# A decoder block on one core: score, key and value products of rounded parts, a turned router product, a new order of the stages and a deeper last stage

## The chip, the core and the metric

The kernel runs on one core of a Trainium2 chip. A core has TensorE (PE, matrix products), VectorE (DVE), ScalarE (ACT), GpSimd (POOL) and SyncE (SP), which here only issues DMAs. The engines run their own instruction streams in order and wait for each other through semaphores. The metric is the device time of one execution in microseconds (us).

## The reference

The input `x` is 32 sequences of 256 rows of 256 numbers, the context 32 sequences of 120 rows. Everything is float32:

```python
x = _layernorm(x + self_attention(x))          # 8 heads of 32; w_qkv, b_qkv, w_proj, b_proj
x = _layernorm(x + cross_attention(x, ctx))    # 4 heads of 64; Wq, Wkv, Wo; mask (all ones)
x = _layernorm(x + ffn(x))
# ffn: probs = softmax(x @ router_w.T) over 8 experts, the best 2 of them by weight;
#      out = sum of weight * (relu(x @ w1[e]) @ w2[e]) over those two
```

## The kernel before

**Stage A, attention and routing.** Two sequences make a pair; there are 16 pairs. The work of one pair is cut into some 40 named stages per engine (`qk`: queries and keys, `s`: scores, `z`: transposed scores, `pv`: weighted values, `proj`, `x1_T`, `kx`, `vx`, `qx`, `sx`, `zx`, `pvx`, `wo` for the cross attention, `x2_T`, `logits`, `rank`, `send` for the router). `PE_ORDER`, `ACT_ORDER`, `DVE_ORDER`, `POOL_ORDER` and `SP_ORDER` (L69 to L98) are tables written out by hand: an entry `(lag, name, arg)` puts a stage into pass n for pair n - lag, so that one pass works on several pairs at once. `passes` (L397) writes the first passes out, then loops, then writes the last ones out. Engines follow their table strictly; nothing reorders them.

**Banks.** PSUM has 8 banks. Four (`SC0`) hold `qk`, `s` and `z`, one `pv`, and three go round all other stages in the order of `PE_ORDER` (`place_uses`). A stage on TensorE waits until its bank has been read out by ACT or DVE.

**Scores.** A unit `s` (L601) or `z` (L627) is one sequence and four heads of 32: for each half of the rows, four matmuls on four 32-row groups of the array, one for each head and bank. `qkT` is plain float32, and the trace shows two matmul records for each such product. `z` first adds a bias with four `pick` matmuls (L636) of rounded type (fp32r), which have one record each. ACT takes the exponentials of `s` in place (L902), each after DVE's maximum (L1088).

**Products of rounded parts.** `split_mm` (L564) is how the projections are done already: both factors are split into a head of type fp32r (ACT, rounding on writing) and the rest (DVE, subtraction), and three of the four products are added in PSUM:

```python
for c in range(C):
    for a, b in ((0, 0), (0, 1), (1, 0)):
        mm = pe.matmul(dst, lhs(a, c), rhs(b, c), ...)
```

**Stage B, the experts.** Rows are scattered by expert in HBM; 72 tiles of 256 rows are loaded, multiplied and scattered back (L849, L567). **Stage C** adds the two expert results of each row to its own, normalises and stores: 16 groups of two sequences. Per group SP issues two loads and one store of 512 KB, DVE adds and takes statistics (`c_stats`, L1348), POOL the inverse root (L1448), ACT normalises (`c_normalise`, L997). Two groups have buffers, and a new sum waits for the normalisation two groups before (`cout_ready`).

## Time and profile before

| | us |
|---|---|
| median of 3 runs (lowest, highest) | 1353.79 (1347.79, 1357.57) |
| the profiled execution | 1350.0 |
| its span, first to last instruction | 1347.4 |
| stage A, first transposes to first expert tile (20.8 to 1006.9) | 986.1 |
| stage B to the first load of stage C (1006.9 to 1253.6) | 246.7 |
| stage C (1253.6 to 1347.4) | 93.8 |

Engines over the span: PE 1106.2 us busy (82%), weight loads 885.9 (66%), DVE 914.1 (68%), ACT 805.9 (60%), POOL 393.6 (29%); the mean granted TensorE clock is 0.899. The shares are averages over three stages with different limits, so the rows below go stage by stage. A row of stretches gives the busy time of each engine in it and the number of instructions in brackets; a row of the timeline gives the start, the length from the first start to the last end, the engine, the line and the shape.

### The profile page before, as it was taken

What the parts mean: (1) busy time and instruction counts of PE and PEld (TensorE: products, weight loads), DVE (VectorE), ACT (ScalarE), POOL (GpSimd) and SP (SyncE); (2) the same over time, 40 slices, a digit from 0 to 9 for tenths busy, and PEclk for the clock granted to TensorE, in tenths of its full rate; (3) what the DMA queues carried; (4) which work ended last, traced back from release to release, by engine and by line L of the source; (5) the groups of instructions that cost most, each with busy time, mean ns of one, the idle gap of its engine ahead of it and who ended that gap; (6) DMA issues with size and microseconds to landing.
All of it is one profiled execution on the core that took longest, in us unless ns stands there. A gap on an engine that the chain in (4) does not pass through costs nothing.

```text
span 1347.4 us, 31944 instructions
## 1 busy us (share of the span) xinstructions
PE 1106.2 (82%) x9888; PEld 885.9 (66%) x9889; DVE 914.1 (68%) x2575; ACT 805.9 (60%) x2459; POOL 393.6 (29%) x404
## 2 busy tenths in 40 slices
PE   3598998999989999898998989989619999999000
PEld 2376776767767676676766767666419999999000
DVE  4464866767577585766758667585348888888454
ACT  1567767687586765858668576684315555555134
POOL 0010223222232222312123221232234555565221
PEclk9698998999899898999989989898759999999555
DMA  7000101010110101101011010102044555554786
GB/s 242 8 17 11 32 27 58 16 41 18 38 56 16 41 16 41 56 0 56 16 41 47 9 56 16 41 21 76 32 133 127 166 156 163 163 159 136 256 289 223
DMA packets 60022, 104.78 MB, mean 78 GB/s; under 512 B 14032, under 2 KB 23120, under 8 KB 59984
## 3 DMA queue, kind: packets, MB, share of 16 engines
q1 hardware_dynamic: 46928, 68.49, 17.4%
q0 software_dynamic: 13056, 35.80, 7.2%
q8 instruction: 21, 0.34, 0.1%
q14 instruction: 17, 0.14, 0.0%
HBM read 55.87 MB, written 48.40 MB: 77 GB/s over the span
## 4 chain that ended last, share of the span: by engine, by line
PE 59%; DVE 17%; ACT 13%; issue 7%; DMA 2%; POOL 1%; SPq 1%; DVEq 1%; ACTq 0%; POOLq 0%
PE bank L567 31%; ACT bank L902 5%; ACT bank L953 5%; DVE sb_nmax L1088 5%; PE bank L640 4%; DVE sb_x L1139 3%; PE bank L779 3%; PE bank L794 3%; PE bank L849 2%; PE bank L813 2%; PE bank L636 2%; PE bank L769 2%; ACT sb_bx L1002 2%; PE bank L611 2%; DVE sb_resid L1122 2%
## 5 line engine op out<-in xcount | busy, mean ns | idle before, releaser
L902 ACT ACTIVATE bank<-bank,sb_nmax 128x256 f32<-128x256 f32 x512 | 232.3, 474 | 43.9 <-DVE sb_nmax L1088 43.9
L567 PE MATMUL bank<-sb_split_area 128*128 128x256 f32 (+1 forms) x1344 | 240.8, 334 | 3.1 <-DVE sb_split_area L1062 1.6
L567 PEld LDWEIGHTS bank<-sb_split_area 128*128 128x128 f32 x1344 | 202.9, 190 | 37.8 <-issue 10.9
L1427 POOL DMA_INDIRECT expert_rows<-sb_x,sb_place x128 | 129.2, 1009 | 243.4 <-DVE sb_place L1272 205.7
L1409 POOL TENSOR_TENSOR sb_rstd<-sb_var_eps,sb_minus_half 128x2 f32<-128x2 f32 x64 | 46.4, 724 | 497.5 <-DVE sb_var_eps L1134 497.5
L1439 POOL DMA_INDIRECT expert_results<-sb_qkT,sb_bdest x144 | 139.1, 966 | 111.3 <-DVE sb_qkT L1340 86.2
L1088 DVE TENSOR_REDUCE sb_nmax<-bank 128x2 f32<-128x512 f32 x256 | 158.8, 684 | 16.5 <-PE bank L611 14.9
L916 ACT ACTIVATE sb_w<-bank 128x512 f32<-128x512 f32 x256 | 131.9, 606 | 25.4 <-PE bank L640 25.4
L567 PE MATMUL bank<-sb_split_area,sb_w_now 128*128 128x256 f32 x864 | 119.4, 288 | 1.1 <-DVE sb_w_now L1326 1.1
L902 ACT ACTIVATION_READ_ACCUMULATOR bank<-bank,sb_nmax 128x1 f32 x512 | 119.6, 234 | 0.0
L567 PE MATMUL bank<-sb_split_area,sb_bhT 128*128 x864 | 115.3, 282 | 0.1
L567 PEld LDWEIGHTS bank<-sb_split_area,sb_bhT 128*128 128x128 f32 x864 | 108.8, 188 | 0.3 <-issue 0.3
L984 ACT CAST sb_split_area<-bank 128x512 fp32r<-128x512 f32 x72 | 42.3, 587 | 110.5 <-PE bank L849 110.5
L567 PEld LDWEIGHTS bank<-sb_split_area,sb_w_now 128*128 128x128 f32 x864 | 106.4, 191 | 1.5 <-DVE sb_w_now L1326 1.5
L636 PE MATMUL bank<-sb_bhT,sb_pick 4*128 4x256 f32 x512 | 62.0, 469 | 40.6 <-ACT bank L902 39.0
L953 ACT ACTIVATE bank<-bank,sb_nmaxx 128x120 f32<-128x120 f32 x256 | 85.9, 342 | 9.8 <-DVE sb_nmaxx L1173 9.8
L611 PE MATMUL bank<-sb_qkT 32*128 32x256 f32 x1024 | 75.2, 408 | 15.4 <-ACT sb_w L916 7.6
L640 PE MATMUL bank<-sb_qkT 32*128 32x256 f32 x1024 | 87.6, 427 | 0.0
L1062 DVE TENSOR_TENSOR sb_split_area<-bank,sb_split_area 128x512 fp32r<-128x512 f32 x64 | 44.0, 688 | 49.2 <-ACT sb_split_area L927 49.2
L1002 ACT ACTIVATE sb_bx<-sb_qkT,sb_cshift,sb_crstd 128x256 f32<-128x256 f32 x64 | 33.1, 588 | 66.3 <-DVE sb_cshift L1372 66.3
L611 PEld LDWEIGHTS bank<-sb_qkT 32*128 32x128 f32 x1024 | 48.4, 188 | 30.4 <-issue 29.3
L1122 DVE TENSOR_TENSOR sb_resid<-bank,sb_x 128x512 f32<-128x512 f32 x32 | 22.1, 692 | 66.4 <-PE bank L567 66.4
(156 smaller groups left out, 2196.2 us busy)
## 6 DMA issues: line engine op xcount, KB each, us to landing
sb_bx<-expert_rows SPq DMA_DIRECT2D x72, 258.0 KB, 2.8
sb_pads<-expert_results SPq DMA_DIRECT2D x32, 512.0 KB, 4.7
sb_x_tm<-in_x SPq DMA_DIRECT2D x16, 512.0 KB, 3.3
out<-sb_bx SPq DMA_DIRECT2D x16, 512.0 KB, 3.3
sb_w<-in_L_ffn_w SPq DMA_DIRECT2D x2, 2048.0 KB, 8.0
sb_ctx_tm<-in_ctx SPq DMA_DIRECT2D x16, 240.0 KB, 3.2
expert_results<-sb_qkT,sb_bdest POOLq DMA_INDIRECT x144
expert_rows<-sb_pads SPq DMA_DIRECT2D x1, 2064.0 KB, 9.9
```

The lines of the kernel that those rows point to most:

```text
L567: mm = pe.matmul(dst, lhs(a, c), rhs(b, c), start=(c == 0 and a == b), stop=(c == C - 1 and a == 1))
L611: mm = pe.matmul(bank(("s", arg, r))[:, t * S:(t + 1) * S], qkT[rows, g, b * S + t * P:b * S + (t + 1) * P], qkT[rows, C + g, b * S:(b + 1 ...
L636: pe.matmul(bank(("z", arg, r))[:, k * S:(k + 1) * S], pick[rows, g, :], nbT[rows, b, :], start=True, stop=False)
L640: mm = pe.matmul(bank(("z", arg, r))[:, k * S:(k + 1) * S], qkT[rows, C + g, b * S + k * P:b * S + (k + 1) * P], qkT[rows, g, b * S:(b + 1 ...
L902: last = nc.scalar.activation(ps[:, t * S:(t + 1) * S], ps[:, t * S:(t + 1) * S], ACT.Exp, bias=nmax[:, b, t, h:h + 1], accum_out=esum[:, ...
L916: nc.scalar.activation(pT[:, (b * G + g) % 2, r, :], bank(use)[:, :], ACT.Exp).then_inc(*freed(use))
L953: last = nc.scalar.activation(ps[:, n * M:(n + 1) * M], ps[:, n * M:(n + 1) * M], ACT.Exp, bias=nmaxx[:, b, i, g, t:t + 1], accum_out=esum ...
L1002: last = nc.scalar.activation(cout[:, q, i, :], csum[:, q, i, :], ACT.Identity, bias=cshift[:, q, i:i + 1], scale=crstd[:, q, i:i + 1])
L1088: nc.vector.tensor_reduce(nmax[:, b, :, R * g + r], bank(use)[:, :].rearrange("p (t s) -> p t s", t=T), AX.X, ALU.max, negate=True).then_i ...
L1122: nc.vector.tensor_tensor(resid[:, k, rows, :], bank(use)[:, :].rearrange("p (t c) -> p t c", t=T), other[:, rows, :], ALU.add).then_inc(* ...
L1427: pool.indirect_dma_start(lists, bass.IndirectOffsetOnAxis(ap=place[:, i, k:k + 1], axis=0), x2[:, k, i, :], None).then_inc(rows_sent, 16)
L1439: pool.indirect_dma_start(results, bass.IndirectOffsetOnAxis(ap=bdest[:, s, t:t + 1], axis=0), by[:, s % SENDS, t, :], None).then_inc(by_s ...
```

## The change

1. `qkT` is kept as head and rest (in `qk_area`, fp32r), and each score product is three products of one record. ACT writes all four heads of `qk` and DVE all four rests; before each wrote two of the four. The scale is folded into the query weights, the value bias through `w_proj` into the output bias, so `v` is only copied out, half by ACT and half by DVE.
2. Context, keys and values: `ctxT` and `wkv` are split likewise; `kx` and `vx` go through `split_mm`.
3. The router's weights, padded to 32 columns, are the stationary side on four 32-column groups; the result is copied out by ACT and turned back with one transpose (`lgT`, then `logits`). `rank` uses 5 matmuls in place of 8.
4. All five tables are new; part of the cross attention runs one pass later and `gate2`, `rank` and `send` at lag 3. Four first and three last passes are written out.
5. Stage C has four slots in place of two: the sums go to a buffer of their own, are normalised in place and stored from there. The second sequence of a group is summed by POOL. All 16 groups are written out.

The first place is TensorE's queue in the loop, from `qk` to the first score unit. Before, `qk` (24 matmuls of 512 columns) is followed by `wo` (L567), two `pv` (L660) and `s` (L611):

```order
L567 MATMUL bank<-sb_split_area 128x512 x24
...
L567 MATMUL bank<-sb_split_area 128x256 x12
L660 MATMUL bank<-sb_w,sb_v 32x256 x8
...
L611 MATMUL bank<-sb_qkT 128x256 x8
```

Now, with the context's transposes (L700) and `proj` (L571) in between:

```order
L571 MATMUL bank<-sb_split_area 128x512 x24
...
L700 MATMUL bank<-sb_const,sb_ctx_tm 128x120 x4
...
L571 MATMUL bank<-sb_split_area,sb_oT 128x256 x12
...
L616 MATMUL bank<-sb_qk_area 128x256 x24
```

Less stands between `qk` and the unit that needs its banks read out, and the unit has 24 matmuls of one record where it had 8 of two.

The second place is TensorE's queue from the fourth score unit to the transposed scores that need its four banks back. Before, `s` (L611), `pv`, the context's transposes (L694), the cross scores (L741, L749), then `z`:

```order
L611 MATMUL bank<-sb_qkT 128x256 x8
...
L660 MATMUL bank<-sb_w,sb_v 32x256 x8
...
L694 MATMUL bank<-sb_const,sb_ctx_tm 128x120 x4
...
L741 MATMUL bank<-sb_penalty,sb_ident_bf 128x480 x2
L749 MATMUL bank<-sb_kxT,sb_qxT 128x120 x8
...
L636 MATMUL bank<-sb_bhT,sb_pick 128x256 x4
```

Now `x2_T` (L677, twice), `kx` (L571 of `sb_ctxT`), the turned router product (L817), `qx` (L571 of 512 columns, twice 6) and the transpose of the logits (L825) stand there:

```order
L616 MATMUL bank<-sb_qk_area 128x256 x24
...
L677 MATMUL bank<-sb_const,sb_x 128x128 x4
...
L571 MATMUL bank<-sb_ctxT,sb_wkv_hl 128x256 x12
...
L817 MATMUL bank<-sb_x2T,sb_router 32x128 x8
...
L571 MATMUL bank<-sb_split_area 128x512 x6
...
L825 MATMUL bank<-sb_const,sb_router_T 128x128
...
L641 MATMUL bank<-sb_bhT,sb_pick 128x256 x4
```

The cross scores have moved behind `z`, and longer work has come in front of it.

The third place is SP's queue at the start of stage C. Before, six loads (`sb_pads`), then in a loop one or two loads for each store (`sb_bx`):

```order
L525 DMA sb_pads<-expert_results 128x2x512 x6
...
L525 DMA sb_pads<-expert_results 128x2x512
...
L531 DMA out<-sb_bx 128x2x512
```

Now fourteen loads (into the dead expert weights) stand ahead of the first store, and two loads ahead of each later one:

```order
L533 DMA sb_w<-expert_results 128x2x512 x14
L538 DMA out<-sb_pads 128x2x512
L533 DMA sb_w<-expert_results 128x2x512 x2
```

Loads run up to four groups ahead, and a store stands behind the loads of later groups.

The diff, cut to its core:

```diff
-FIRST_PASSES, LAST_PASSES = 3, 2
+FIRST_PASSES, LAST_PASSES = 4, 3
 PE_ORDER = [
-    (2, "wo", 0), (2, "pvx", 1), (1, "pv", (0, 1)), (0, "x_T", 0), (1, "z", (1, 1)), (1, "proj", 0), (0, "qk", 0),
...
+    (1, "pv", (0, 1)), (3, "rank", 0), (0, "x_T", 0), (1, "z", (1, 1)), (2, "sx", 1), (2, "nbxT", 0), (0, "qk", 0),
...
 SP_ORDER = [
-    (1, "xload", 0), (1, "ctxload", 0), (2, "maskload", 0),
+    (1, "ctxload", 0), (2, "maskload", 0), (0, "xload", 0),
 ]
...
+            for c in range(C):
+                mm = pe.matmul(bank(("oT", 0))[:, 0:D], xb[:, 0, c * P:(c + 1) * P], raw_weights[1][:, c * D:(c + 1) * D],
+                               start=(c == 0), stop=(c == C - 1))
+            mm.then_inc(bias_product, 1)
...
                 for t in range(T):
-                    for r in range(R):
-                        rows = slice(HD * r, HD * r + HD)
-                        mm = pe.matmul(bank(("s", arg, r))[:, t * S:(t + 1) * S],
-                                       qkT[rows, g, b * S + t * P:b * S + (t + 1) * P],
-                                       qkT[rows, C + g, b * S:(b + 1) * S], start=True, stop=True)
...
+                    for x, y in ((0, 0), (0, 1), (1, 0)):
+                        for r in range(R):
+                            rows = slice(HD * r, HD * r + HD)
+                            mm = pe.matmul(bank(("s", arg, r))[:, t * S:(t + 1) * S],
+                                           qkT[rows, x, g, b * S + t * P:b * S + (t + 1) * P],
+                                           qkT[rows, y, C + g, b * S:(b + 1) * S], start=(x == y), stop=(x == 1))
...
+                    mm = split_mm(bank(use)[:, j * MW:(j + 1) * MW], lambda a, c: wkv_hl[:, a, c, j * P:(j + 1) * P],
+                                  lambda b, c: ctxT[:, b, c, :])
...
+            def logits_T(p, _):
...
+                for c in range(C):
+                    for i in range(TT):
+                        mm = pe.matmul(bank(use)[HD * i:HD * (i + 1), 0:P], router_sb[:, c, :],
+                                       x2T[:, c, i * P:(i + 1) * P], start=(c == 0), stop=(c == C - 1))
                 mm.then_inc(*done(use))
+
+            def logits(p, _):
+                use = ("logits", 0)
+                pe.wait_ge(*read_out(("lgT", 0), p))
+                pe.wait_ge(*free_for(use, p))
+                pe.transpose(bank(use)[:, 0:P], router_T[:, :], ident).then_inc(*done(use))
...
+                for j in range(2 * C):
+                    act.wait_ge(*written(("qk", j), p))
+                    nc.scalar.activation(qkT[:, 0, j, :], bank(("qk", j))[:, :], ACT.Identity, bias=bqk[:, j:j + 1])\
+                      .then_inc(qk_head, 1)
+
+            def v(p, _):
+                act.wait_ge(*written(("v", 0), p))
+                nc.scalar.copy(v_sb[:, 0:T, :], bank(("v", 0))[:, :].rearrange("p (t d) -> p t d", t=T))\
+                  .then_inc(*freed(("v", 0)))
+
+            def ctx_T(p, _):
+                act.wait_ge(*written(("ctx_T", 0), p))
+                nc.scalar.copy(ctxT[:, 0, :, 0:NB * M], bank(("ctx_T", 0))[:, 0:C * NB * M].rearrange("p (c n) -> p c n", c=C))\
+                  .then_inc(ctx_head, 1)
+
+            def logits_T(p, _):
+                act.wait_ge(*written(("lgT", 0), p))
+                nc.scalar.copy(router_T[:, :], bank(("lgT", 0))[:, 0:P]).then_inc(*freed(("lgT", 0)))
...
+                for j in range(2 * C):
+                    dve.wait_ge(qk_head, p * (2 * C) + j + 1)
+                    nc.vector.scalar_tensor_tensor(qkT[:, 1, j, :], bank(("qk", j))[:, :], bqk[:, j:j + 1], qkT[:, 0, j, :],
+                                                   ALU.add, ALU.subtract).then_inc(*freed(("qk", j)))
...
+            for n in range(CQ):
+                for j in range(CB):
+                    load_sums(n, j)
+            for n in range(C_GROUPS):
+                if n + CQ < C_GROUPS:
+                    for j in range(CB):
+                        sp.wait_ge(csum_ready[j], n + 1)
+                        load_sums(n + CQ, j)
+                if n >= 2:
+                    store_group(n - 2)
...
+            def c_stats(n):
+                q = n % CQ
+                if n >= CQ:
+                    dve.wait_ge(cout_stored[q], 16 * (n // CQ))
+                dve.wait_ge(cy_loaded[q * CB], 16 * (n // CQ) + 16)
+                nc.vector.tensor_tensor(csum[:, q, 0:T, :].rearrange("p t c -> p (t c)"),
+                                        cy_of[q // 2][:, q % 2, 0, 0, :], cy_of[q // 2][:, q % 2, 0, 1, :],
+                                        ALU.add).then_inc(csum_ready[0], 1)
                 for j in range(CB):
...
+                    dve.wait_ge(csum_ready[j], n + 1)
...
+            def c_sum(n):
+                q = n % CQ
+                if n >= CQ:
+                    pool.wait_ge(cout_stored[q], 16 * (n // CQ))
+                pool.wait_ge(cy_loaded[q * CB + 1], 16 * (n // CQ) + 16)
+                nc.gpsimd.tensor_tensor(csum[:, q, T:2 * T, :].rearrange("p t c -> p (t c)"),
+                                        cy_of[q // 2][:, q % 2, 1, 0, :], cy_of[q // 2][:, q % 2, 1, 1, :],
+                                        ALU.add).then_inc(csum_ready[1], 1)
...
+            for n in range(C_GROUPS):
+                q = n % CQ
+                act.wait_ge(cshift_ready, n + 1)
                 for i in range(CB * T):
+                    last = nc.scalar.activation(csum[:, q, i, :], csum[:, q, i, :], ACT.Identity,
                                                 bias=cshift[:, q, i:i + 1], scale=crstd[:, q, i:i + 1])
                 last.then_inc(cout_ready, 1)
```

## Rows read from the trace of the kernel before

**Rows 1.** Stretches: start:end, length, busy time by engine (instructions), PE clock, DMA.

```profile
20.80:71.40 50.60, 31.59 (x233) 21.74 (x233) 16.77 (x35) 25.06 (x83) 2.23 (x1) 0.74 0.17 57
...
127.20:864.90 737.70, 688.65 (x6400) 517.45 (x6396) 514.01 (x1535) 517.52 (x1769) 189.76 (x195) 0.95 0.10 34
...
920.40:1006.90 86.50, 46.01 (x342) 34.52 (x340) 44.16 (x151) 25.26 (x65) 26.82 (x25) 0.73 0.23 78
1006.90:1253.60 246.70, 238.97 (x2016) 237.78 (x2016) 207.91 (x432) 129.87 (x216) 139.08 (x144) 0.98 0.52 153
1253.60:1347.40 93.80, 0.00 (x0) 0.00 (x0) 50.56 (x192) 33.06 (x64) 16.51 (x16) 0.50 0.80 268
```

**Rows 2.** Stretches: two single passes of stage A (PE, PEld, DVE, ACT, POOL).

```profile
127.20:182.20 55.00, 50.65 (x496) 38.39 (x492) 39.58 (x119) 39.71 (x137) 14.67 (x15) 1.00 0.11 36
...
523.60:582.70 59.10, 54.82 (x496) 40.60 (x492) 39.55 (x119) 39.82 (x136) 14.59 (x15) 0.91 0.10 32
```

**Rows 3.** Timeline of PE in one pass: start, length, engine, line.

```profile
410.48 0.39 PE L636 MATMUL bank<-sb_bhT,sb_pick 4*128 4x256 f32 x4
...
411.78 1.70 PE L567 MATMUL bank<-sb_split_area,sb_oT 128*128 128x256 f32 x12
413.31 7.08 PE L567 MATMUL bank<-sb_split_area 128*128 128x512 f32 x36
...
422.19 1.15 PE L611 MATMUL bank<-sb_qkT 32*128 32x256 f32 x16
423.26 3.13 PE L567 MATMUL bank<-sb_split_area 128*128 128x256 f32 x24
...
430.20 1.79 PE L704 MATMUL bank<-sb_ctxT,sb_wkv 128*128 128x240 f32 x8
431.82 1.89 PE L714 MATMUL bank<-sb_wkv,sb_ctxT 128*120 128x256 f32 x8
434.45 0.66 PE L671 MATMUL bank<-sb_const,sb_x 128*128 128x128 f32 x4 [0.73 <-DVE sb_x L1139]
...
436.11 1.95 PE L813 MATMUL bank<-sb_router,sb_x2T 128*128 128x8 f32 x16
437.92 0.42 PE L623 MATMUL bank<-sb_const,sb_nb_parts 128*128 128x128 f32 x2
...
451.37 0.59 PE L636 MATMUL bank<-sb_bhT,sb_pick 4*128 4x256 f32 x4 [2.07 <-ACT bank L902]
```

**Rows 4.** Chain of waits in that pass: start, length, what.

```profile
459.09 0.43 PE bank L640 x8
```

**Rows 5.** Stretch behind the 2.07 us wait: the clock.

```profile
451.20:458.00 6.80, 6.45 (x44) 4.66 (x44) 2.58 (x17) 5.23 (x24) 4.58 (x5) 0.50 0.33 117
```

**Rows 6.** What PE waited for, 300 to 860 us: total, times, longest.

```profile
PE bank L636 <- ACT bank L902: 20.7, 10, 2.1
PE bank L671 <- DVE sb_x L1139: 7.3, 10, 0.7
```

**Rows 7.** Instructions by form, whole run: busy us, mean ns, idle before.

```profile
L902 ACT ACTIVATE bank<-bank,sb_nmax 128x256 f32<-128x256 f32 x512 | 232.3, 474 | 43.9 <-DVE sb_nmax L1088 43.9
...
L1427 POOL DMA_INDIRECT expert_rows<-sb_x,sb_place x128 | 129.2, 1009 | 243.4 <-DVE sb_place L1272 205.7 <-issue 37.7
...
L1331 DVE SCALAR_TENSOR_TENSOR sb_bhT<-bank,sb_bhT 128x512 fp32r<-128x512 f32 x72 | 49.3, 685 | 3.4 <-ACT sb_bhT L992 3.4
...
L1403 POOL TENSOR_TENSOR sb_xb<-sb_x_tm,sb_bproj 128x1024 f32<-128x1024 f32 x16 | 37.5, 2343 | 20.3 <-DVE sb_cve L1048 20.3
...
L1069 DVE TENSOR_SCALAR sb_qkT<-bank,sb_bq_scaled 128x512 f32<-128x512 f32 x16 | 12.0, 750 | 3.0 <-PE bank L567 3.0
L888 ACT ACTIVATE sb_qkT<-bank,sb_bq_scaled 128x512 f32<-128x512 f32 x16 | 11.0, 688 | 40.5 <-PE bank L567 40.5
```

**Rows 8.** Timeline of the setup on DVE: the rests of the weights.

```profile
16.91 3.56 DVE L1043 TENSOR_TENSOR sb_split_area<-sb_w,sb_split_area 128x1536 fp32r<-128x1536 f32 x4
```

**Rows 9.** Timeline of stage C: one group.

```profile
1264.14 2.07 ACT L1002 ACTIVATE sb_bx<-sb_qkT,sb_cshift,sb_crstd 128x256 f32<-128x256 f32 x4 [19.40 <-DVE sb_cshift L1372]
1266.34 1.29 DVE L1355 TENSOR_TENSOR sb_qkT<-sb_pads 128x512 f32<-128x512 f32 x2 [2.24 <-ACT sb_bx L1002]
...
1269.61 2.07 ACT L1002 ACTIVATE sb_bx<-sb_qkT,sb_cshift,sb_crstd 128x256 f32<-128x256 f32 x4 [3.39 <-DVE sb_cshift L1372]
```

**Rows 10.** Stretches of stage C: last two numbers are DMA share and GB/s.

```profile
1255.00:1261.00 6.00, 0.00 (x0) 0.00 (x0) 3.11 (x12) 0.00 (x0) 0.00 (x0) 0.50 1.01 372
1266.00:1338.00 72.00, 0.00 (x0) 0.00 (x0) 42.27 (x158) 27.16 (x53) 13.08 (x13) 0.50 0.83 272
```

More of the change, by code:

```diff
@@ L394, in freed, with passes @@
             return emptied[BANK_OF[use]], 1
-        def passes(engine, order, stages):
+        def passes(engine, order, stages, loop_end=PAIRS):
             def one(i, n=None):
@@ L403, in passes @@
                 one(n, n)
-            with engine.Fori(FIRST_PASSES, PAIRS) as i:
+            with engine.Fori(FIRST_PASSES, loop_end) as i:
                 one(i)
-            for n in range(PAIRS, PAIRS + LAST_PASSES):
+            for n in range(loop_end, PAIRS + LAST_PASSES):
                 one(n, n)
@@ L557, in _ @@
+            for n in range(C_GROUPS - 2, C_GROUPS):
+                store_group(n)
+            for q in range(CQ):
+                sp.wait_ge(cout_stored[q], 16 * (C_GROUPS // CQ))
         @block.tensor
@@ L702, in kx @@
                 for j in range(C):
-                    for c in range(C):
-                        mm = pe.matmul(bank(use)[:, j * NB * M:(j + 1) * NB * M], wkv_sb[:, c, j * P:(j + 1) * P],
-                                       ctxT[:, c, :], start=(c == 0), stop=(c == C - 1))
+                    mm = split_mm(bank(use)[:, j * MW:(j + 1) * MW], lambda a, c: wkv_hl[:, a, c, j * P:(j + 1) * P],
+                                  lambda b, c: ctxT[:, b, c, :])
                 mm.then_inc(*done(use))
@@ L711, in vx @@
                 pe.wait_ge(*free_for(use, p))
-                for b in range(NB):
-                    for c in range(C):
-                        mm = pe.matmul(bank(use)[0:M, b * D:(b + 1) * D], ctxT[:, c, b * M:(b + 1) * M],
-                                       wkv_sb[:, c, D:2 * D], start=(c == 0), stop=(c == C - 1))
+                for n in range(NB):
+                    mm = split_mm(bank(use)[0:M, n * D:(n + 1) * D], lambda a, c: ctxT[:, a, c, n * M:(n + 1) * M],
+                                  lambda b, c: wkv_hl[:, b, c, D:2 * D])
                 mm.then_inc(*done(use))
@@ L804, in x2_T @@
                 batch_T(("x2_T", b), p, b, x2[:, 0, :, :])
[L806 to L807 removed]
+            def logits_T(p, _):
+                use = ("lgT", 0)
                 for b in range(NB):
@@ L836, in _ @@
                         "ctx_T": ctx_T, "kx": kx, "vx": vx, "x1_T": x1_T, "qx": qx, "sx": scores_x, "nbxT": bias_x_T,
-                        "zx": scores_x_T, "pvx": pvx, "wo": wo, "x2_T": x2_T, "logits": logits, "rank": rank})
+                        "zx": scores_x_T, "pvx": pvx, "wo": wo, "x2_T": x2_T, "lgT": logits_T, "logits": logits, "rank": rank})
             pe.wait_ge(w2_ready, 1)
```

252 lines of the change are left out of this document (105 added, 147 removed), and 27 rows, old and new, of tables (ACT_ORDER, DVE_ORDER, PE_ORDER).

## The prediction

> **What bounds the kernel now.** I read the stretches by stage first. Attention and routing are 986 of the span's 1347.4 us, and 13 steady passes of them take 737.7 us, 56.7 each [rows 1]. In a pass TensorE is busy 688.65/13 = 53.0 us, VectorE 39.5, ScalarE 39.8: TensorE, in order, sets the pass, and it idles 3.7 us. The expert stage is TensorE's too (239.0 of 246.7 us) and is not touched. In stage C no engine is near full and DMA is at 0.80 of its share.
>
> Then single passes. One at full clock (1.00, which is 2.4 GHz) takes 55.0 us, one at a mean of 0.91 takes 59.1 [rows 2]; the mean pass is 1.7 us over the first. Where the clock goes shows in the timeline and the waits: ahead of the transposed scores TensorE stands 2.07 us for ScalarE to read the score banks [rows 3], ten times in the ten passes from 300 to 860 us, and .7 us for VectorE once a pass [rows 6]. Behind the long wait the clock is 0.50 (1.2 GHz) for 6.8 us [rows 5]. The other 0.9 us of idle time per pass is in pieces of some .3.
>
> Stage C goes by its groups: the sum on VectorE ended a 2.24 us wait on the normalisation of two groups before, and normalisations start 1269.61 − 1264.14 = 5.47 us apart [rows 9]. When only loads run, DMA moves 372 GB/s at a share of 1.01; in the loop 272 at 0.83 [rows 10].
>
> **Scores.** One group here means four matmuls of 256 columns on four row groups. A plain float32 product of one half is two such records, and the chain gives 0.43 us for two groups [rows 4], .215 each. A unit `s` takes 423.26 − 422.19 = 1.07 us: four groups, .86, and .21 to get in and out. A unit `z` takes 411.78 − 410.48 = 1.30 [rows 3]: the two rounded groups of `pick` add .23, so .12 each. Now a unit has six rounded groups instead of four float32 ones, `z` two more as before: `s` .21 + 6 × .12 = .93, `z` .21 + 8 × .12 = 1.17. Eight units a pass save 8 × .135 = **1.1 us**. The trace does not show a rounded group with 32 rows (`pick` has 4). One end is half a float32 group, .107; the other is twice .12 = .24, a weight load laid open before each group (a load is 517.45/6396 = .081 us in the passes [rows 1]). I take .12, the only rounded group on row groups there is, with 48 of them a pass: −1.7 to +4.6 us.
>
> The Trainium skill ("FP8 and Floating Point Precision", section "TensorE Precision Notes") has a true FP32 product take four passes through the array. By that, three passes for four would turn .43 us per half into .32 and save 1.7 us a pass, some 10 us more over the kernel; the trace has .43 for two records and .12 for a rounded one, so a factor of 1.8 per group, and the row decides.
>
> **Keys, values, router.** `kx` takes 1.62 us and `vx` 433.72 − 431.82 = 1.90 (the .73 us wait taken off the next start) [rows 3]. Each becomes 12 rounded matmuls of 240 or 256 columns, like the projection of 12, 1.53 us [rows 3]: **−.46**. `logits`, 16 records in 1.81 us, becomes eight products of 128 columns on four column groups and a transpose. A plain 128x128 product is .21 us (.42 for two [rows 3]); four groups at once make it two steps, .42, with .2 for entry and exit .6, and .3 for the transpose: **−.9**. If the column groups ran one after another it would be 8 × .21 + .3 = 2.0, +.2; the other end is .4 + .2, −1.2. `rank` with five small matmuls for eight: nothing, its weights are what `pv` and the others hide. TensorE's work falls by 2.45 us a pass.
>
> **Waits.** The 2.07 us wait goes: in the new order two `x2_T` (.66 at most each [rows 3]), `kx` (1.5), the router (.6), `qx` (12 of 512 columns at 7.08/36 = .2 [rows 3], 2.4) and the logits' transpose (.3) stand between the fourth score unit and the transposed scores, near 6 us, while ScalarE reads the banks in eight exponentials of .474 [rows 7], 3.8. New waits come in: the second `wo` needs weighted values that VectorE scales behind a score unit's maxima (about one operation of 512 columns, .69 to .75 [rows 7]); one `z` needs a bias for which VectorE stands behind the first cross maxima, and the next ScalarE behind the cross exponentials (I put .4 and .3, half an operation each). With small ones as now (0.9) the pass idles 2.3 us for 3.7: **−1.4**, between −3.7 and 0. The first score unit after `qk` has a transpose and a projection in front (.6 + 1.53 [rows 3], 2.1); the last bank of `qk` needs a head on ScalarE and a rest on VectorE, .69 + .69 [rows 7] = 1.4: covered, and 1.4 a pass if that cover were gone.
>
> **Clock.** The low stretches follow the long wait [rows 5]; without it I credit half of the 1.7 us: **−.85**, between −1.7 and 0.
>
> **The other engines.** ScalarE gets two more heads of `qk` (2 × .69), half of `v`, the head of the context and the turned logits: +2.9, so 42.7 us. VectorE gives up two biased copies at .75 and writes four rests at .685 [rows 7], with `kx` and context +.6: 40.1. Both lie under a pass of 52. On POOL six sends, 1.01 + 37.7/128 = 1.3 us each [rows 7], now stand ahead of the first inverse root and two more behind it: 7.9 us for six, from the start of the pass, while its result is first used by the normalisation that VectorE has behind three score units and the first `wo`, more than half way through the pass; if that came sooner, the pass would grow by what is missing. `xload` now stands behind two other loads on SP and serves the next pass; `ln2` now waits for sends that lie ahead of it in the same pass. I cost these at nothing.
>
> A pass is then 56.7 − 2.45 − 1.4 − .85 = **52.0 us**, and 14 of them (13 and the last full one) give **−66**.
>
> **Edges.** The first passes lose the cross scores to later ones: −3 of the 50.6 us of the first [rows 1]. The tail of 86.5 us takes on the work that went a pass later, little of it beside other work, less what moved out: +3, between −6 and +10. In the setup VectorE's rests of the weights take 3.56 us for 3072 columns [rows 8]; 1024 more are a third of that with ScalarE's rounding beside it: +2.
>
> **Stage C.** Four slots end the wait on the normalisation. What is left per group: VectorE one sum (.65) and the statistics, 2.7 us; POOL 2343 ns per 1024 columns [rows 7], so 1.17 for its sum, and the inverse root, 2.2; ScalarE 2.07 [rows 9]; and 1.573 MB of DMA, 4.2 us at 372 GB/s, 4.8 at 272/.83 = 328 [rows 10]. DMA is last; I take 4.6, between a pure read and the mix. 16 × 4.6 + 6 at the ends = 80 us for 93.8: **−14**, between −21 and 0 (nothing if a store that stands behind four groups' loads must land before its slot is summed into again).
>
> Sum: 1350.0 − 66 − 3 + 3 + 2 − 14 = **1272 us**. The profiled execution, 1350.0, is 0.3% under the median of the runs.
>
> **Rivals.**
> - *The reading of banks takes TensorE's place.* ScalarE's 2.9 us more lie between products that wait for it: `s`, `qk`, `x2_T` and the logits now all go through ScalarE. Then the waits stay at 3.7, no clock is won back, and half of the 2.9 comes on top: 55.7 us a pass, 1350 − 14 − 12 = **1324**; with the whole of it 1344. For it: two of the waits in [rows 3, 6] are of this kind. Against it: ScalarE idles 17 us a pass. The Trainium skill ("TensorEngine Tiling (Array Packing)", section "PSUM Bottleneck") says that after a speedup by tiling the copies out of PSUM may become the bound. Chance .18.
> - *Slower: the 48 rounded groups of a pass do not hide their weight loads.* At .24 each, scores cost +4.6, with −.46 and −.9 a pass is 3.3 us longer, waits and clock as now: 1350 + 46 − 12 = **1384**. It decides from .19 us a group on. For it: a unit has six groups' loads where it had four, each for half the streaming time. Against it: `pick` at .12, with the next loads under it [rows 3]. Chance .06.
> - *The order does all it could:* idle time under 1 us a pass and full clock, 56.7 − 2.45 − 3 − 1.7 = 49.6: 1350 − 100 − 12 = **1238**. For it: full-clock passes exist [rows 2]. Against it: the new order brings the three waits named above. Chance .12.
> - *Stage C does not do what it says:* the store's landing becomes the cycle and nothing is won: 1286, inside the forecast.
>
> Forecast .60 (1245 to 1305), these .18, .06 and .12 (stage C counts in the forecast), .04 for something else. The range reaches down to the third and up to the middle of the first: **1232 to 1324**. About 1% is what a measurement of this kernel can tell from no change: faster by more .89, within .05 (the first rival at its worst), slower by more .06.
>
> **What would show it.** In the trace after: `s` .93 and `z` 1.17 us from start to start of the next; `kx` and `vx` 1.5 each; the turned logits .6; a pass of 52 us, with no wait near 2 us on ScalarE ahead of the transposed scores, and idle pieces of under .7; ScalarE 42.7 us busy a pass; a granted clock of .97 or more in the passes; stage C with groups 4.6 us apart and a DMA share near 1; the expert stage still 247. The forecast falls if a score unit takes over 1.5 us, if a wait of over 1 us for ScalarE or VectorE stands in every pass, if the clock stays at .95, or if stage C keeps 5.4 us a group.

## The result, and the profile after

The changed kernel takes 1308.2 us (median of 4 runs, 1304.62 to 1311.23), the kernel before 1353.05 beside it: a ratio of 0.967 (95% interval 0.962 to 0.972). That is 45 us faster, where 78 were forecast. The time lies inside the range of 1232 to 1324, but above the forecast's own band of 1245 to 1305, in the part that the range holds for the first rival. The profiled execution has a span of 1303.4 us and takes 1305.2.

The stretches of the changed kernel, in the same columns as [rows 1]: thirteen passes, the tail up to the first expert tile, the expert stage, stage C, and one pass alone.

```profile
126.32:828.80 702.48, 651.41 (x7310) 512.46 (x7307) 535.39 (x1540) 541.45 (x1836) 187.81 (x187) 0.95 0.10 34
828.80:978.20 149.40, 99.96 (x968) 75.65 (x965) 90.19 (x293) 71.88 (x229) 50.19 (x48) 0.83 0.20 62
978.20:1224.50 246.30, 238.54 (x2016) 237.34 (x2016) 208.88 (x432) 129.71 (x216) 139.27 (x144) 0.98 0.54 153
1224.50:1303.40 78.90, 0.00 (x0) 0.00 (x0) 45.11 (x176) 33.06 (x64) 43.03 (x32) 0.50 0.88 319
...
395.38:449.96 54.58, 50.74 (x563) 39.87 (x563) 41.30 (x119) 41.63 (x143) 15.05 (x15) 0.94 0.11 35
```

Both kernels can be cut at the same places, from the first transposes of one pair to those of another. Then the spans add up:

| stretch | before | after | difference | forecast |
|---|---|---|---|---|
| up to the first transposes | 20.8 | 23.9 | +3.1 | +2 |
| first two passes | 106.4 | 102.4 | −4.0 | −3 |
| thirteen passes | 737.7 | 702.5 | −35.2 | −61 |
| last transposes to first expert tile | 142.0 | 149.4 | +7.4 | −2 (a full pass −4.7, tail +3) |
| expert stage | 246.7 | 246.3 | −0.4 | 0 |
| stage C | 93.8 | 78.9 | −14.9 | −14 |

So 26 of the 34 missing us lie in the thirteen passes, 9 in the tail. A pass takes 54.0 us and not 52.0. TensorE's busy time fell from 53.0 to 651.41/13 = 50.1 us, a little more than forecast. But it idles 3.9 us where it idled 3.7, and the clock is 0.95 as before: what the removed waits should have brought is not there.

TensorE's waits in those thirteen passes (total us, times, longest) name where it went:

```profile
PE bank L628 <- DVE sb_nb_parts L1123: 30.8, 13, 2.4
PE bank L641 <- DVE sb_bhT L1130: 6.9, 13, 0.6
PE bank L616 <- ACT bank L921: 6.8, 13, 0.5
PE bank L571 <- DVE sb_oT L1135: 2.2, 11, 0.2
```

The 2.07 us wait for ScalarE of [rows 3] is gone. In its place stands one of 2.4 us ahead of the transposes of the first bias (`nbT`, L628), for VectorE's `nb`. Its place is seen in VectorE's timeline of one pass, beside POOL's. First VectorE (start, length, line, what, idle time before):

```profile
418.60 0.18 DVE L1115 TENSOR_TENSOR sb_nb<-sb_nmax,sb_lse 128x16 f32<-128x16 f32 x1 [0.59 <-ACT sb_lse L928]
418.81 2.44 DVE L1119 CAST sb_nb_parts<-sb_nb 128x8 fp32r<-128x8 f32 x2
421.28 0.24 DVE L1123 TENSOR_TENSOR sb_nb_parts<-sb_nb,sb_nb_parts 128x8 fp32r<-128x8 f32 x2
```

Then POOL at the same time:

```profile
418.10 0.72 POOL L1424 TENSOR_TENSOR sb_rstd<-sb_var_eps,sb_minus_half 128x2 f32<-128x2 f32 x1 [2.39 <-DVE sb_var_eps L1154]
418.81 2.34 POOL L1418 TENSOR_TENSOR sb_xb<-sb_x_tm,sb_bproj 128x1024 f32<-128x1024 f32 x1
```

Two copies of 16 numbers a row take 2.44 us, and they begin at the very moment at which POOL begins to add the projection's bias to the next rows (`xb`). The first of the two takes as long as POOL's addition. VectorE waits for nothing that a semaphore knows: the stall is in the length of the instruction. Behind the wait the clock goes down, as in [rows 5]:

```profile
421.00:422.00 1.00, 0.34 (x2) 0.29 (x2) 0.97 (x5) 0.00 (x0) 0.14 (x1) 0.76 0.00 0
422.00:423.00 1.00, 1.00 (x6) 0.53 (x6) 0.74 (x3) 0.00 (x0) 0.00 (x0) 0.50 0.50 72
...
427.00:428.00 1.00, 1.00 (x7) 1.00 (x7) 0.82 (x2) 1.00 (x7) 0.00 (x0) 0.50 0.00 0
```

TensorE is wholly busy there, at 0.50 of its clock (1.2 GHz).

### The profile page after: what moved, and what is told of

Same layout as the page of the kernel before. It is cut to its first block, busy times and chain, and to the rows that moved or that the text cites. A ratio compares the mean times of both kernels' runs of the same rounds, so it can differ in the third digit from the quotient of the medians.

```text
span 1303.4 us, 34085 instructions
## 1 busy us (share of the span) xinstructions
PE 1061.7 (81%) x11012; PEld 882.3 (68%) x11013; DVE 939.9 (72%) x2583; ACT 836.3 (64%) x2539; POOL 427.2 (33%) x420
## 4 chain that ended last, share of the span: by engine, by line
PE 64%; ACT 15%; issue 8%; DVE 7%; POOL 3%; DMA 2%; SPq 1%; DVEq 0%; ACTq 0%; POOLq 0%
PE bank L571 41%; ACT bank L921 9%; PE bank L616 3%; PE bank L646 3%; PE bank L753 3%; ACT bank L972 3%; PE bank L856 2%; PE bank L677 2%; PE bank L641 2%; DVE sb_nmax L1108 2%; ACT sb_w L935 2%; PE bank L798 2%; POOL sb_pads L1465 1%; PE bank L745 1%; DVE sb_nmaxx L1194 1%
## 5 line engine op out<-in xcount | busy, mean ns | idle before, releaser
L571 PE MATMUL bank<-sb_split_area 128*128 128x256 f32 (+1 forms) x1344 | 262.9, 354 | 2.5 <-DVE sb_split_area L1078 1.4
L571 PEld LDWEIGHTS bank<-sb_split_area 128*128 128x128 f32 x1344 | 219.1, 209 | 40.5 <-issue 12.9
L1454 POOL DMA_INDIRECT expert_results<-sb_w,sb_bdest x144 | 139.3, 967 | 110.9 <-DVE sb_w L1361 85.7
L571 PE MATMUL bank<-sb_split_area,sb_qk_area 128*128 128x256 f32 x864 | 119.5, 288 | 1.2 <-DVE sb_qk_area L1347 1.2
L571 PE MATMUL bank<-sb_split_area,sb_bhT 128*128 x864 | 115.1, 282 | 0.1
L1003 ACT CAST sb_split_area<-bank 128x512 fp32r<-128x512 f32 x72 | 42.3, 587 | 110.2 <-PE bank L856 110.2
L571 PEld LDWEIGHTS bank<-sb_split_area,sb_bhT 128*128 128x128 f32 x864 | 108.0, 190 | 0.3 <-issue 0.3
L571 PEld LDWEIGHTS bank<-sb_split_area,sb_qk_area 128*128 128x128 f32 x864 | 106.6, 191 | 1.6 <-DVE sb_qk_area L1347 1.6
L946 ACT CAST sb_split_area<-bank 128x512 fp32r<-128x512 f32 x64 | 36.1, 588 | 77.9 <-PE bank L798 59.1
L616 PE MATMUL bank<-sb_qk_area 32*128 32x256 f32 x1536 | 64.8, 299 | 23.3 <-ACT bank L921 21.4
L616 PEld LDWEIGHTS bank<-sb_qk_area 32*128 32x128 f32 x1536 | 52.9, 190 | 38.8 <-issue 38.7
L1094 DVE SCALAR_TENSOR_TENSOR sb_qk_area<-bank,sb_bqk,sb_qk_area 128x512 fp32r<-128x512 f32 x64 | 45.5, 747 | 43.7 <-ACT sb_qk_area L896 43.7
L646 PE MATMUL bank<-sb_qk_area 32*128 32x256 f32 x1536 | 67.3, 282 | 0.0
L1020 ACT ACTIVATE sb_pads<-sb_pads,sb_cshift,sb_crstd 128x256 f32<-128x256 f32 x64 | 33.1, 588 | 51.3 <-DVE sb_cshift L1391 51.3
L666 PE MATMUL bank<-sb_w,sb_v 128*32 128x256 f32 x1024 | 66.0, 387 | 0.0
```

What stands on the lines that cost most here:

```text
L571: mm = pe.matmul(dst, lhs(a, c), rhs(b, c), start=(c == 0 and a == b), stop=(c == C - 1 and a == 1))
L616: mm = pe.matmul(bank(("s", arg, r))[:, t * S:(t + 1) * S], qkT[rows, x, g, b * S + t * P:b * S + (t + 1) * P], qkT[rows, y, C + g, b * S: ...
L646: mm = pe.matmul(bank(("z", arg, r))[:, k * S:(k + 1) * S], qkT[rows, x, C + g, b * S + k * P:b * S + (k + 1) * P], qkT[rows, y, g, b * S: ...
L666: mm = pe.matmul(bank(use)[HD * r:HD * (r + 1), g * S:(g + 1) * S], v_sb[:, b * T + k, h * HD:(h + 1) * HD], pT[:, (b * G + g) % 2, r, k * ...
L1094: nc.vector.scalar_tensor_tensor(qkT[:, 1, j, :], bank(("qk", j))[:, :], bqk[:, j:j + 1], qkT[:, 0, j, :], ALU.add, ALU.subtract).then_inc ...
L1454: pool.indirect_dma_start(results, bass.IndirectOffsetOnAxis(ap=bdest[:, s, t:t + 1], axis=0), by[:, s % SENDS, t, :], None).then_inc(by_s ...
```

## The experiments

Theory A: VectorE and POOL cannot both read the state buffer (the memory of all tiles named `sb_`) by the pair of reads that they share, and POOL's `xb` holds it for a whole instruction; that delays the bias, TensorE waits, and the clock falls behind the wait. The rivals: the bias is late because ScalarE is late (the forecast's first rival), or the clock falls there anyway.

### xb last

```diff
-    (3, "send", 3), (1, "rs1", 1), (0, "xb", 0),
-    (2, "rs2", 0), (2, "rs2", 1), (1, "mask", 0), (2, "copy", 0),
+    (3, "send", 3), (1, "rs1", 1),
+    (2, "rs2", 0), (2, "rs2", 1), (1, "mask", 0), (2, "copy", 0), (0, "xb", 0),
```

> The changed kernel with one edit: POOL adds the projection's bias to the next rows (xb, 128x1024, 2.34 us) as the last stage of its pass, behind the copy of the rows, in place of behind the second inverse root. Theory A (the pair of reads that VectorE and POOL share is held by xb for its whole length, and VectorE's first copy of 16 bias columns, 2.37 us instead of .16, stands behind it; TensorE then waits 2.4 us for the bias, and the clock falls behind that wait): the copy is back at .16 to .25 us, the wait ahead of the bias transposes falls from 2.4 to under .4 us, the passes run at a granted clock of .99 or more, a pass goes from 54.0 to about 50.3 us, the kernel from 1308 to 1255 to 1265. Rival B (the bias is late because ScalarE's exponentials and logarithm are late, the copy only shows it): the wait stays near 2 us and the kernel at 1300 to 1310. Rival C (the wait goes, but the clock falls at this place for another reason): the pass falls by 2.2 us alone, the clock stays at .95, the kernel at about 1278.

Measured: 1246.8 us (4 runs), a ratio of 0.923 (0.921 to 0.926) to the kernel before, where the changed kernel has 0.967. The thirteen passes, VectorE's copies in the whole run (busy us, mean ns), and the wait that is left of the 30.8 us:

```profile
123.40:772.30 648.90, 623.63 (x7310) 489.90 (x7307) 505.00 (x1540) 542.58 (x1836) 188.46 (x187) 1.00 0.11 37
```

```profile
L1119 DVE CAST sb_nb_parts<-sb_nb 128x8 fp32r<-128x8 f32 x64 | 7.9, 169 | 1.1
```

```profile
PE bank L628 <- DVE sb_nb_parts L1123: 2.3, 11, 0.2
```

In the changed kernel the copies' row is `38.6, 648`. A pass is 49.9 us, at full clock in all thirteen. Of the 4.1 us won per pass, (651.41 − 623.63)/13 = 2.1 are TensorE's own busy time, which is the same work at a higher clock, and 2.0 are idle time (3.9 to 1.9). Theory A holds on the copy, the wait and the clock, and both rivals fall; the kernel's time missed what was expected by 8 us, on the fast side (1246.8 under 1255). At its new place `xb` runs beside VectorE's maxima, which read a bank, and takes 2.38 us. This version beats both kernels.

### xb in four

```diff
-                nc.gpsimd.tensor_tensor(xb[:, :, :], x_tm[:, :, :], ...)
+                for i in range(TT):
+                    last = nc.gpsimd.tensor_tensor(xb[:, i, :], x_tm[:, i, :], bproj[:, :], ALU.add)
+                last.then_inc(xb_ready, 1)
```

> The changed kernel with xb at its old place, but as four additions of 256 columns in place of one of 1024. Theory A (the shared reads are held for one instruction at a time): VectorE's first copy waits for one quarter, about .6 us, in place of 2.37, perhaps its second copy for one more; the wait ahead of the bias transposes falls to .4 to 1.3 us; the pass is between the changed kernel's and that of the run with xb last, 51 to 53 us, the kernel 1265 to 1290. Rival (the two share the bandwidth, or the copy waits for xb as a whole): the copy still takes 2.3 us or more and the time stays at 1305 to 1312.

Measured: 1296.9 us, a ratio of 0.962 (0.960 to 0.963), hardly better than one piece; TensorE's wait is 2.5 us in the profiled execution, which took 1305.8 (the other four 1294.5 to 1297.8). The theory's numbers missed, and so did the rival's time and its copy of 2.3 us; the trace says why. VectorE, then POOL:

```profile
360.43 1.43 DVE L1119 CAST sb_nb_parts<-sb_nb 128x8 fp32r<-128x8 f32 x2
361.89 1.32 DVE L1123 TENSOR_TENSOR sb_nb_parts<-sb_nb,sb_nb_parts 128x8 fp32r<-128x8 f32 x2
```

```profile
360.42 2.76 POOL L1419 TENSOR_TENSOR sb_xb<-sb_x_tm,sb_bproj 128x256 f32<-128x256 f32 x4
```

VectorE has four small instructions in a row here, two copies and two subtractions. Now each of the four waits for one of POOL's four pieces: .74, .77, .64 and .76 us in place of .16 each. The two engines take turns, one instruction at a time, and 1.43 + 1.32 = 2.75 is as long as POOL's four. I had counted one or two turns, not four. That the reads are held for an instruction is borne out; a split did not help here, where as many instructions of the other engine follow.

### xb in halves, one of them last

```diff
+            def x_bias_2(p, _):
+                nc.gpsimd.tensor_tensor(xb[:, T:TT, :], x_tm[:, T:TT, :], ...).then_inc(xb_ready, 1)
...
-    (2, "rs2", 0), (2, "rs2", 1), (1, "mask", 0), (2, "copy", 0),
+    (2, "rs2", 0), (2, "rs2", 1), (1, "mask", 0), (2, "copy", 0), (0, "xb2", 0),
```

> The changed kernel with xb in two halves of 512 columns: the first at the old place, the second as the last stage of the pass. A middle dose of the stall. Theory A: VectorE's first copy stands behind 1.17 us of POOL's work in place of 2.34, and nothing follows on POOL there; TensorE's wait ahead of the bias transposes is 1.2 to 1.4 us, the pass is 1.0 to 1.2 us over the 49.9 of the run with xb last by the wait alone, and the clock decides the rest: 50.9 to 51.1 us and 1258 to 1265 if it stays at 1.00 behind a wait of this length, 52 to 52.5 us and 1275 to 1285 if it falls in proportion. Rival (two instructions in place of one bring the stall twice, as four pieces did): the wait stays at 2.3 us and the kernel at 1295 to 1308.

Measured: 1256.8 us, a ratio of 0.934 (0.931 to 0.938). The waits from 230 to 780 us and the thirteen passes:

```profile
PE bank L628 <- DVE sb_nb_parts L1123: 14.5, 11, 1.3
```

```profile
123.72:782.08 658.36, 620.80 (x7310) 489.41 (x7307) 518.96 (x1540) 541.25 (x1836) 190.57 (x200) 1.00 0.11 36
```

The first copy takes 1.28 us and TensorE waits 1.3; the pass is 50.6 us, .7 over the run with xb last (1.0 to 1.2 were expected; a later wait of .15 us is gone here, and TensorE's busy time is .2 us lower), and the clock stays at 1.00. So the stall follows the length of POOL's instruction, and the clock does not follow the wait in proportion: 1.3 us in each pass left it whole, 2.4 us brought it down in twelve passes of thirteen. The length of the longest wait does not settle it either, as the run with the bias copy first shows below.

### The scores as plain products

```diff
-                    for x, y in ((0, 0), (0, 1), (1, 0)):
-                        for r in range(R):
...
+                    for r in range(R):
+                        mm = pe.matmul(..., qkT[rows, 0, g, ...].bitcast(F32), qkT[rows, 0, C + g, ...].bitcast(F32), ...)
```

> The run with xb last, but each score product is one plain float32 product (two records) of the heads of queries and keys in place of three rounded ones; the rests are still written, so ScalarE's and VectorE's work stays the same; they are left out of the scores. By the forecast's term for the scores: a unit s goes from .93 to 1.07 us, z from 1.17 to 1.30, eight units make +1.1 us a pass and the kernel is 15 to 18 us slower than the run with xb last, if TensorE sets the pass there. If the reading of banks by ScalarE and VectorE sets it, the difference is under 5 us.

Measured: 1260.5 us beside 1246.8 for xb last, 13.7 us more, a little under the 15 to 18 expected. Its thirteen passes:

```profile
126.55:785.75 659.20, 637.32 (x6478) 483.78 (x6475) 505.34 (x1540) 543.23 (x1836) 188.50 (x187) 1.00 0.11 36
```

TensorE is busy (637.32 − 623.63)/13 = 1.05 us longer a pass, the 1.1 of the forecast; the pass is 50.7 us, .8 longer, as .25 us of it falls into waits that were there. TensorE sets the pass; if the reading of banks did, under 5 us were expected.

### Stage C's second sum on VectorE

```diff
-                nc.vector.tensor_tensor(csum[:, q, 0:T, :]..., cy_of[q // 2][:, q % 2, 0, 0, :], ...)
+                for j in range(CB):
+                    nc.vector.tensor_tensor(csum[:, q, j * T:(j + 1) * T, :]..., cy_of[q // 2][:, q % 2, j, 0, :], ...)
...
-            def c_sum(n):
```

> The changed kernel with stage C's second sum on VectorE again in place of POOL; the four slots stay. If DMA sets the group (share .95 and 4.4 us a group now, VectorE 2.8 us busy a group, so 3.5 with two sums): stage C stays at 78 to 81 us, 4.4 to 4.5 us a group, and the slots alone made the gain of 15 us. If moving the sum made part of it: stage C 83 to 90 us, 4.8 us a group or more.

Measured: 1307.7 us (2 runs), a ratio of 0.970 (0.967 to 0.973) to the kernel before: the same as the changed kernel's 0.967. Stage C and its middle in this run, and below them the same middle of the changed kernel:

```profile
1224.00:1303.20 79.20, 0.00 (x0) 0.00 (x0) 49.66 (x192) 33.07 (x64) 18.30 (x16) 0.50 0.88 318
1246.00:1278.00 32.00, 0.00 (x0) 0.00 (x0) 22.00 (x85) 14.52 (x28) 7.05 (x7) 0.50 1.02 362
```

```profile
1247.00:1279.00 32.00, 0.00 (x0) 0.00 (x0) 20.41 (x80) 14.52 (x28) 20.73 (x15) 0.50 1.03 363
```

DMA is full in both. In the changed kernel POOL's sum takes longer beside VectorE's, too: it starts .05 us behind it and ends 1.12 us after it.

```profile
1247.15 0.69 DVE L1374 TENSOR_TENSOR sb_pads<-sb_w 128x512 f32<-128x512 f32 x1 [5.42 <-DMA out<-sb_pads]
...
1247.20 1.76 POOL L1465 TENSOR_TENSOR sb_pads<-sb_w 128x512 f32<-128x512 f32 x1 [6.57 <-DMA out<-sb_pads]
```

POOL's 1.76 us are 1.17 by the rate of [rows 7], and the rest behind VectorE's instruction. It seems to cost nothing, since both engines then wait for the landing of a store, and stage C is no longer than in the run without it. Moving the sum made no part of the gain. That the four slots made it is what is left; a run with two slots and the new order of transfers was not made.

### The bias copy ahead of the cross maxima, and rank later

```diff
-    (1, "sx", 0), (0, "nbT", 1), (2, "gate1", 0),
+    (0, "nbT", 1), (1, "sx", 0), (2, "gate1", 0),
```

> The run with xb last, and on VectorE the second bias copy (nbT 1, .42 us) ahead of the first cross maxima (1.22 us) in place of behind them. In the run with xb last TensorE waits .53 us a pass for that copy ahead of the transposed scores. If the copy's place is what ends this wait: the wait goes, the maxima come .4 us later, the pass falls from 49.9 by .3 to .5 us, the kernel from 1247 to 1240 to 1243. If ScalarE's cross exponentials, which now start later, end the next wait: no change, 1244 to 1249.

Measured: 1266.7 us, a ratio of 0.941 to the kernel before where xb last has 0.923, so some 20 us slower; both expectations missed. The waits from 230 to 780 us:

```profile
PE bank L834 <- DVE sb_chosen_any L1276: 10.6, 10, 1.1
PE bank L616 <- ACT bank L921: 5.8, 11, 0.5
PE bank L641 <- ACT sb_w L935: 4.8, 10, 0.5
```

The .5 us wait for the bias copy is gone. The chain of small instructions that chooses the experts stands behind it on VectorE and is later now, and TensorE waits 1.1 us for it at `rank` (L834), near the head of its queue, and .5 us for ScalarE's exponentials behind the later cross maxima. The pass is 51.2 us on the mean, and here the clock comes in again, without any long wait. Two passes in a row, both with these waits:

```profile
277.25:329.21 51.96, 49.40 (x567) 38.73 (x563) 38.87 (x119) 41.74 (x142) 15.10 (x15) 0.97 0.11 36
329.21:379.73 50.52, 47.89 (x566) 37.66 (x563) 38.88 (x119) 41.69 (x142) 15.09 (x15) 1.00 0.11 37
```

Five passes of the thirteen have 0.97, the others 1.00, and what tells them apart was not found. The next run puts `rank` two stages later on TensorE (the texts of these runs say three) and one on VectorE, on top of this (and of the edit of the section below):

```diff
-    (1, "pv", (0, 1)), (3, "rank", 0), (0, "x_T", 0), (1, "z", (1, 1)), (2, "sx", 1), ...
+    (1, "pv", (0, 1)), (0, "x_T", 0), (1, "z", (1, 1)), (3, "rank", 0), (2, "sx", 1), ...
```

> Both edits (bias copy ahead of the cross maxima, w2 behind the sends), and the five small products of rank three stages later on TensorE and one later on VectorE. With the bias copy first, TensorE waited 1.05 us a pass for rank's input, and the pass was 1.3 us longer. If that wait alone is the loss, the pass comes to 49.4 to 49.7 us and the kernel to 1236 to 1240; if VectorE's chain for rank, now delayed, makes the next rests and maxima late instead, the pass stays at 50.5 to 51.3 and the kernel at 1253 to 1265.

Measured: 1280.5 us, 52.4 us a pass, clock 0.97: worse again, and over both times expected. `rank`'s wait is gone, and a longer one for ScalarE came ahead of the transposed scores:

```profile
PE bank L641 <- ACT sb_w L935: 23.8, 13, 1.9
```

The same move of `rank` without the bias copy, still with the edit of the section below:

> xb last, w2 behind the sends, and rank three stages later, with the bias copy at its old place. In the run with xb last nothing waits for rank, so moving it should change little: 49.8 to 50.0 us a pass and 1241 to 1246; a longer pass (over 50.3 us) would say that VectorE's order at the pass's start, not the bias copy, is what costs.

Measured: 1258.0 us and 50.9 us a pass at a clock of 1.00, beside 1247.0 and 49.9 for the same kernel without the move, on the same chip: 1.0 us a pass for a move that nothing seemed to wait for. TensorE's waits from 230 to 780 us that the kernel without the move does not have there:

```profile
PE bank L641 <- ACT sb_w L935: 4.9, 10, 0.5
PE bank L764 <- DVE sb_nbx_parts L1212: 4.3, 11, 0.4
PE bank L745 <- DVE sb_split_area L1078: 2.7, 10, 0.3
```

They make 1.1 us a pass, as much as the loss. So the order at the pass's start on VectorE and TensorE costs by itself. Each of the three runs removed the wait that it aimed at, or aimed at none, and each lost. Which of the remaining instructions makes ScalarE late in the two last runs was not followed further.

### The subtraction of w2 behind the last sends

The stall seems to work the other way, too, at the end of stage A. In the run with xb last, one of POOL's last eight sends:

```profile
906.23 0.96 POOL L1442 DMA_INDIRECT expert_rows<-sb_x,sb_place  x1 [0.30 <-issue]
907.49 5.25 POOL L1442 DMA_INDIRECT expert_rows<-sb_x,sb_place  x1 [0.30 <-issue]
913.05 0.96 POOL L1442 DMA_INDIRECT expert_rows<-sb_x,sb_place  x1 [0.30 <-issue]
```

and VectorE beside it:

```profile
907.50 4.41 DVE L1337 TENSOR_TENSOR sb_split_area<-sb_w,sb_split_area 128x4096 fp32r<-128x4096 f32 x1
```

```diff
             dve.wait_ge(w2_head, 1)
+            dve.wait_ge(rows_sent, 16 * TILES * TOPK)
             nc.vector.tensor_tensor(w2_hl[:, 1, :, :, :], w2_sb[:, :, :, :], w2_hl[:, 0, :, :, :], ALU.subtract)
```

> The run with xb last, and VectorE's subtraction of the expert weights' heads (w2, 128x4096, two operands in SBUF, 4.4 us) waits until the last rows are sent. In the kernels so far it runs beside POOL's last eight sends, and one of these takes 5.26 us in place of .96. By the same theory, in the other direction (a VectorE instruction with two operands in SBUF holds the shared reads): all eight sends take .96 to 1.08 us, the last one ends 4.3 us sooner, the first expert tile starts 3.5 to 4.3 us sooner, and the kernel takes 1243 against 1247, if the subtraction, which now ends behind the first tiles' transposes, does not hold up the first products with w2. Rival (the long send is POOL's own, a descriptor queue that is full): the sixth send keeps 5 us and the time stays or grows by up to 4 us.

Measured: 1243.3 us (5 runs) against 1246.8, but with a ratio to the kernel before of 0.923 (0.921 to 0.926), the same as without it. So both were run once more on one chip:

> The run with xb last once more, beside the following ones on one chip, since a difference of 4 us is looked for: 1243 to 1249 by the earlier run.

> The run with xb last and w2 behind the last sends, beside the same kernel without it. By its trace (all eight sends .96 to 1.08 us; from the last pass's first transposes to the first expert tile 143.1 us in place of 148.2) it is 3.5 to 5 us faster than its neighbour; if what is won ahead of the expert stage is lost in its first tile (1.67 us of waiting for a rest of w1 stand there), under 3 us.

Measured: 1244.1 us (0.925, 0.923 to 0.927) without it and 1247.0 (0.926, 0.924 to 0.929) with it: the same. The gain of 3.5 to 5 us is not there; the second figure expected, under 3, holds. All eight sends now take .96 to 1.06 us, so VectorE's subtraction beside it is shown as the cause of the long one. But the first expert tile now waits for the subtraction itself. TensorE in the run with it:

```profile
915.03 1.97 PE L856 MATMUL bank<-sb_const,sb_bx 128*128 128x128 f32 x8 [19.68 <-DVE sb_split_area L1338]
```

From the last `rank` to the first tile it takes 915.03 − 895.05 = 20.0 us, and 915.05 − 893.52 = 21.5 without the edit: 1.5 of 4.3 us won, which a measurement of this kernel cannot tell. This edit and the bias copy ahead of the cross maxima together:

> The run with xb last with both of these edits (the bias copy ahead of the cross maxima, the weights' subtraction behind the last sends). If both gains are there and add: 1236 to 1240. If only the second: 1243.

Measured: 1264.3 us, beside 1266.7 with the bias copy alone. Both expected times missed, because the bias copy's gain is a loss.

## Why the prediction was right, and where it was not

**Luck in the number.** By the forecast's own signs it fell: a wait of over 1 us for VectorE stands in every pass, and the clock stayed at .95. That 1308.2 is inside the range owes to the range's upper part, which was there for the first rival, and that rival is not what happened.

**What the change is worth on TensorE: near.** Forecast −2.45 us a pass, measured 53.0 − 50.1 = −2.9 at the same mean clock. The scores are 1.1 of it, and the run with plain products gave 1.05. The piece sizes, from start to start of the next in the run with xb last: `s` .91 (forecast .93), `z` 1.16 to 1.18 (1.17), the turned router .58 (.6), its transpose .20 (.3). By the estimate from the Trainium skill's four passes for true FP32 ("FP8 and Floating Point Precision", section "TensorE Precision Notes") the scores would have been worth 1.7; the measured 1.05 leaves the row's 1.1. One size was off: `kx` is 1.62 us, what it was, and not 1.53. The pieces followed here make 2.4 us; where the rest of the 2.9 lies was not followed.

**The other engines' load: right in size.** ScalarE 41.65 us a pass (forecast 42.7), VectorE 505.00/13 = 38.8 without the stall (40.1, a sum that its own terms do not give: 39.5 − 1.5 + 2.7 + .6 is 41.3, and the .69 of a copy of `v` that went to ScalarE is left out). The first rival, reading of banks as the bound, is excluded: the plain products cost what TensorE's time says, and with xb last ScalarE has the same work in a pass of 49.9.

**POOL's order at nothing: wrong, and the costliest step.** This is the step that failed: it was put at nothing, and it cost 4.1 us a pass, 2.0 of idle time and 2.1 by the clock. The forecast looked at POOL's sends and at when their results are needed. It left out that `xb`, which stood last but for the sends, had moved to a place directly behind the second inverse root, which starts when VectorE has its variance, so it falls each time on the same instructions of VectorE. And it looked at results alone, never at what an instruction holds while it runs. The trace of before had the stall in it. VectorE and POOL at the .73 us wait of [rows 3]:

```profile
432.17 0.68 DVE L1062 TENSOR_TENSOR sb_split_area<-bank,sb_split_area 128x512 fp32r<-128x512 f32 x1
432.76 1.63 DVE L1139 TENSOR_SCALAR sb_x<-sb_resid,sb_mean_var,sb_rstd 128x256 f32<-128x256 f32 x2
...
431.57 2.34 POOL L1403 TENSOR_TENSOR sb_xb<-sb_x_tm,sb_bproj 128x1024 f32<-128x1024 f32 x1
```

L1062, which reads a bank, runs beside `xb` at .68 us, as it does alone. L1139 reads the state buffer only; its pair of instructions takes 1.63 us and ends .48 us behind POOL, about one instruction, while the same step takes a mean of .41 each in the run with xb last. The wait that the forecast put down to VectorE's own work was, by these rows, already this stall, smaller by its place; no run moved `xb` in the kernel before. The Trainium skill ("SBUF — State Buffer", section "SBUF: two separate sides") says that a VectorE instruction in a 2-port mode, or with two operands in the state buffer, and a GpSimd instruction exclude each other at one pair of ports: whichever starts first holds it for the whole instruction, and the other fully blocks. This trace agrees in length: 2.37 us for a copy of .16, beside 2.34 on POOL; in which mode the copy ran, no trace here shows. The same section warns that a DMA issued by GpSimd cannot have its descriptors written while VectorE runs an instruction in a 2-port mode. Here VectorE's is a subtraction with two operands in the state buffer; the send of 5.25 us in place of .96, beside its 4.41, agrees with a hold of that kind.

**Waits: wrong mainly by that one.** Forecast 2.3 us of idle time a pass, measured 3.9; without the stall 1.9. The three new waits that were named came out, with xb last, as: the `z` behind the bias copy .53 us (.4 said), the `z` behind ScalarE .2 (.3), the second `wo` .15 (.7). One more, for the second score unit on ScalarE, is .53. The 2.07 us wait went, as said.

**Clock: wrong in size.** Half of 1.7 us a pass was credited, nothing came, since another wait of the old one's length took its place. Without it the clock is 1.00 in every pass, and the same work costs 2.1 us a pass less: more than the 1.7 that [rows 2] had shown as the whole. That the low stretches follow a long wait holds for these two kernels; it is not all, since the run with the bias copy first has a clock of 0.97 in five passes behind waits of 1.1 us at most.

**The kernel with xb last comes near the third rival.** That one was to have under 1 us of idle time at full clock, 49.6 us a pass and 1238; xb last came to 49.9 and 1246.8, with 1.9 us idle and less work on TensorE than thought.

**The tail: wrong by 9 us.** The last full pass won 1.2 us (54.3 for 55.5) and not 4.7. Behind it stand 95.1 us where there were 86.5: the cross attention of the last pair now runs in passes that have little else. TensorE's two waits for `rank`'s input there are 3.33 and 3.73 us; in the kernel before the first of the two was not there. This was read, not tried.

**Stage C, fill, setup, expert stage: near.** −14.9 for −14, −4.0 for −3, +3.1 for +2, −0.4 for 0. In stage C the groups are 4.4 us apart (4.6 said) and DMA is at 1.03 of its share; the wait that ends last is that for a store's landing, as in the fourth rival, with full DMA behind it; no run tried to shorten it.

## What to carry to other kernels

When a stage moves on one engine, look not only at who needs its result but at what it will run beside: an addition of 2.34 us on POOL with both operands in the state buffer stopped a .16 us copy on VectorE for its whole length, and one line of a table was worth more (61 us) than the change (45). Such a stall shows in no list of waits of the engine that it stops; it shows as an instruction whose mean is several times that of its like (648 ns for 169 here), so compare the durations of one form between two kernels first. In this kernel it paid to put the long POOL instruction beside VectorE's reads of PSUM banks (2.38 us there for 2.34), and a split did not help where several small VectorE instructions followed each other.

## What the hardware showed that was not expected

- VectorE and POOL take turns by instruction: four pieces of POOL delayed four small instructions of VectorE by one piece each, 2.75 us in all, against 2.37 for one piece and one instruction.
- The length of a pass's longest wait did not decide its clock. With 1.3 us the granted clock stayed at 1.00 in all thirteen passes; with 1.1 us (the bias copy first) it was 0.97 in five; with 1.9 us its mean was 0.97; with 2.4 us it was 0.94 to 0.97 in twelve, and 1.00 in the first, which waited 2.2 us. At 2.4 us the half clock began when the wait ended and lasted near 7 us with TensorE busy throughout.
- Two moves of stages of half a microsecond, alone and together, made a pass 1.0 to 2.5 us longer, though the list of waits spoke for the one and not against the other: the list says what ends a wait, not what will end the next.
